# Gated cross-attention layers on eight cores: GpSimd's move of the own scores placed before the key blocks, and five expert weight loads placed seven tiles apart

**Trace summary.** One profiled execution on the slowest core, in us unless ns is written; L12 is line 12 of the kernel. 1 busy time (PEld: TensorE's weight loads), 2 busy tenths in 40 slices (PEclk: granted clock), 3 DMA queues, 4 the chain that ended last, 5 costly groups with the idle time before them and its releaser, 6 DMA issues.

```text
span 688.7 us, 16790 instructions; the slowest of 8 cores (672.7 to 688.7 us)
## 1 busy us (share of the span) xinstructions
PE 633.9 (92%) x6742; PEld 474.8 (69%) x6742; DVE 445.4 (65%) x853; ACT 464.9 (68%) x621; POOL 516.1 (75%) x345
## 2 busy tenths in 40 slices
PE   4899999997989999999999887999999988689988
PEld 4457776675667768777766655787787677667878
DVE  5787665664565765665788755456567865789934
ACT  3797776776767665775976665657776877556642
POOL 6589889786878876996898687769997735558820
PEclk9999999999999999999999999999999999969997
DMA  8689999999999998999999999999999992352000
GB/s 245 186 169 187 208 234 192 216 220 195 204 201 228 241 207 177 237 242 189 223 211 232 234 203 187 235 200 265 232 218 212 202 197 95 76 136 91 2 1 4
DMA packets 370477, 128.04 MB, mean 186 GB/s; under 512 B 354432, under 2 KB 360928, under 8 KB 370016
## 3 DMA queue, kind: packets, MB, share of 16 engines
q1 hardware_dynamic: 358304, 105.20, 84.3%
q10 hardware_dynamic: 12096, 21.77, 12.8%
HBM read 36.43 MB, written 0.11 MB: 53 GB/s over the span
## 4 chain that ended last, share of the span: by engine, by line
PE 52%; DMA 13%; DVE 9%; POOL 9%; issue 8%; SPq 5%; ACT 4%; POOLq 0%; DVEq 0%; ACTq 0%
PE ps L775 17%; PE ps L636 7%; PE ps L638 7%; PE ps L637 7%; DMA W<-third_probabilities 6%; DMA W<-work 4%; PE ps L976 3%; SPq L426 3%; POOL third_probabilities L584 2%; SPq L428 2%; POOL work L584 2%; DVE tile_score_maxima L1442 2%; PE ps L1021 2%; PE ps L954 2%; POOL W L584 2%
## 5 line engine op out<-in xcount | busy, mean ns | idle before, releaser
L1442 DVE TENSOR_REDUCE tile_score_maxima<-ps 128x1 f32<-128x1500 f32 x112 | 192.5, 1718 | 143.5 <-PE ps L638 143.5
L775 PE MATMUL ps<-context_rows,W 128*128 128x128 bf16 (+1 forms) x2688 | 250.7, 220 | 20.0 <-DMA W<-work 8.0
L775 PEld LDWEIGHTS ps<-context_rows,W 128*128 128x128 bf16 (+1 forms) x2688 | 210.4, 96 | 30.7 <-issue 16.3
L775 PE MATMUL ps<-context_rows_low,W 128*128 128x128 bf16 x1344 | 164.4, 217 | 0.0
L1127 ACT ACTIVATE work<-ps,minus_maxima 128x1500 f32<-128x1500 f32 x75 | 113.3, 1510 | 60.2 <-DVE minus_maxima L1449 60.2
L584 POOL TENSOR_TENSOR work<-work 128x1500 bf16<-128x1500 f32 x38 | 116.1, 3055 | 34.5 <-ACT work L1137 29.5
L584 POOL TENSOR_TENSOR third_probabilities<-third_probabilities 128x1500 bf16<-128x1500 f32 x37 | 112.4, 3038 | 37.2 <-ACT third_probabilities L1137 30.3
L775 PEld LDWEIGHTS ps<-context_rows_low,W 128*128 128x128 bf16 x1344 | 129.7, 96 | 5.5 <-issue 1.4
L584 POOL TENSOR_TENSOR W<-work,x_rows 128x1500 bf16<-128x1500 f32 x37 | 112.7, 3046 | 25.8 <-ACT x_rows L1137 19.6
L636 PE MATMUL ps<-context_T,queries_outputs 128*128 128x500 bf16 x336 | 129.0, 384 | 1.8 <-DVE rcol L1507 1.6
L638 PE MATMUL ps<-context_T,queries_outputs 128*128 128x500 bf16 x336 | 128.7, 383 | 0.0
(11 more groups left out here) (277 smaller groups left out, 928.1 us busy)
## 6 DMA issues: line engine op xcount, KB each, us to landing
context_rows<-in_ctx_rows ACTq DMA_DIRECT2D x42, 256.0 KB, 4.0
context_T<-in_ctx_T ACTq DMA_DIRECT2D x42, 250.0 KB, 4.3
W<-in_W SPq DMA_DIRECT2D x3, 768.0 KB, 8.0
M_N_split<-in_V SPq DMA_DIRECT2D x1, 2048.0 KB, 10.7
context_rows<-in_ctx_rows SPq DMA_DIRECT2D x6, 256.0 KB, 8.3
context_T<-in_ctx_T SPq DMA_DIRECT2D x6, 250.0 KB, 7.4
queries_outputs<-M_N_split SPq DMA_DIRECT2D x32, 46.9 KB, 2.1
W<-in_W SPq DMA_DIRECT2D x5, 256.0 KB, 4.6
```

The costliest lines, as they stand in the source:

```text
L775: last = pe.matmul(outputs_of(tau), v[0:n, a, c, :], cx_part(b % 2, low, slice(C * c, C * (c + 1)))[0:n], start=a + c + low == 0, stop=a = ...
L1442: dve.tensor_reduce(m_raw[:, tau % 4:tau % 4 + 1], scores_of(tau), mybir.AxisListType.XY, ALU.max, negate=True).then_inc(sem("m_raw"), 1)
```

**Timings so far.**

| | before |
|---|---|
| time, median of 2 runs | 689.66 us (686.89 to 692.44) |
| the profiled execution | 690.42 us |
| its span, slowest core (core 7) | 688.7 us |
| spans of all cores | 672.7 to 688.7 us |
| busy: TensorE, VectorE, ScalarE, GpSimd | 633.9, 445.4, 464.9, 516.1 us |
| DMA over the span | 128.04 MB, mean 186 GB/s |
| the five early W1 loads | 256.0 KB each, issued at 370.4 to 392.7 us, median 4.6 us from issue to landing |

**Reference program.**

```python
x = x + tanh(g_xattn[0]) * xattn0(layernorm(x), ctx, ctx)        # 16 heads, softmax over 1500 keys
x = x + tanh(g_ffn[0]) * ffn0(layernorm(x))
x = x + tanh(g_xattn[1]) * xattn1(layernorm(x), ctx, ctx, mask)  # 16 heads of 8
x = x + tanh(g_ffn[1]) * ffn1(layernorm(x))

def ffn0(x, Wg, W1, b1, W2, b2):          # the expert chooses its tokens
    xt = x.reshape(n, h)                  # n = 896, h = 128, 8 experts, k = 224
    S = sigmoid(xt @ Wg).T
    G, I = top_k(S, k)                    # per expert, over all 896 tokens
    ex = xt[I]
    hid = gelu(einsum('ekh,ehf->ekf', ex, W1) + b1[:, None, :])
    out = (einsum('ekf,efh->ekh', hid, W2) + b2[:, None, :]) * G[..., None]
    return zeros_like(xt).at[I.reshape(-1)].add(out.reshape(-1, h)).reshape(b, l, h)
```

**Modification.** Two constants are changed and one condition follows them. GpSimd's move of the own scores is done ahead of the first of the twelve key and value items (0) instead of ahead of the fourth (3). The first five loads of expert weights (experts 0, 1, 2, 3, 7) are issued by SyncE behind the transposes of tiles 52, 59, 66, 73 and 80, instead of 70, 71, 72, 73 and 74. Their waits and sizes are as before.

```diff
-W_AT, W1_EARLY = 70, (0, 1, 2, 3, 7)
+W1_EARLY = {52: 0, 59: 1, 66: 2, 73: 3, 80: 7}
...
-OWN_MOVE = 3
+OWN_MOVE = 0
...
-                if tau == W_AT:
+                if tau in W1_EARLY:
                     sp.wait_ge(sem("fold_lo"), 8)
                     sp.wait_ge(sem("ob_mm"), 1)
-                if 0 <= tau - W_AT < len(W1_EARLY):
-                    e = W1_EARLY[tau - W_AT]
+                    e = W1_EARLY[tau]
                     sp.dma_start(W1[:, e], W1_d[:, e]).then_inc(sem("ld_W1"), 16)
```

**Forecast.** The prediction took TensorE to set the pace in the softmax part and a chain through VectorE in the expert part. Spread loads 4 us plus move 4 us gave 8 us off 689.7, so 681.5 us, range 674 to 688.

**Effect.** New time over old: 0.9943, so faster.

The kernel after takes 683.26 us (median of 43 runs, beside 687.12 us for the kernel before, the median of 42 on the same chips). The ratio is 0.9943, with a 95% interval of 0.9922 to 0.9963: 0.57%, or 3.9 us, faster. That is the forecast direction and inside the forecast range, with half of the forecast gain of 8 us. The ratios in this document leave out executions in which the cores of a die ran at a lower clock, and those over 1.5% above the fastest of their kernel, and both profiled executions in this table are of the latter kind.

A forecast was written before the change was run, and what follows sets the result against it.

The forecast's parts named there:

- The move in front: Expert part: GpSimd's earlier move lets VectorE start counting about 6 us earlier, of which about 4 us reach the end.
- The spread loads: Softmax part: putting each load on a tile fetching no context recovers 4 us, between 1 and 8, of TensorE's 9.3 us idle.
- the mask copies: Expert part: six copies, 2.84 us, hold VectorE until 592.68 us before; after, it could take gate rows near 588.7.

**Why the prediction was half right.**

**The move in front: right in mechanism, and nearly in size.** The prediction took 4 us for it: VectorE would count 6 us earlier, and 2 of them would be lost because TensorE reaches the gates' matmuls no sooner than 14.5 us behind the own scores. In the traces counting begins 6.1 us earlier on every core (1.22 instead of 7.35 us behind the own scores), the norm behind the experts 3.1 to 3.6 us earlier, and the last instruction of VectorE 3.9 us earlier (108.7 instead of 112.6 us, mean of eight cores). With the move alone that stretch was 109.1 us, 3.5 us shorter, and the mean of the cores' spans fell by 3.5 us, from 675.2 to 671.7 us. This is the main cause of the measured 3.9 us (0.9943 of the time before, 0.9922 to 0.9963): GpSimd's move of the own scores no longer keeps VectorE from counting, and counting was on the path to the end.

**The spread loads: wrong for the slowest core, which is the metric.** The prediction credited 4 us, half of 9.3 us of TensorE's idle time between 360 and 430 us, on the ground that it came from five loads in a row colliding with context loads. With the loads spread and the move left where it was, the ratio was 1.0001 (0.9967 to 1.0035). Three things were mis-sized in that step:

- Core 7, from which the idle time was read, had 9.5 us of it; the mean of the eight cores was 7.0 us, and 5.8 us in another execution with the loads in a row.
- 2.1 us (3.0 us on core 7) were waits for VectorE's scaled outputs, in the tiles in which it also computes sigmoids. With none of the loads in the softmax part 2.1 us of them stood unchanged.
- Most of the rest did come from the loads, but spreading did not remove their waits. With all five left out of the softmax part (and the move in front) the time was 0.985 of before (0.9805 to 0.9893), and the waits for transposes were 0.5 us per core. In a row there were 5.5 and 4.2 us of such waits in two executions, seven tiles apart 5.4, 4.9 and 3.95 us in three, most of them at 417 to 434 us instead of 383 to 403 us. So the sum of the waits stayed as it was on the tiles that fetch no context. Whether the distance or the choice of tiles mattered was not tried apart.

Nor did the DMA rate single out the stretch of the five loads: on core 7 it was 222 GB/s in the 35 us ahead of it, 227 GB/s in it and 199 GB/s behind it.

The last load alone gave 1.2 us of waits, the first four alone 1.6 us, all five 4.0 to 5.4 us. So the waits do not add up load by load. One reading is that they come when the transposes have fallen behind by more than the tiles in flight can cover. It fits these numbers, but no run shows the lag itself building up.

That the time fell inside the forecast range says little for this step: the range of 674 to 688 us also held the kernel without any gain, at 687.12 us. And the forecast time of 681.5 us is closer to 683.26 us than the gain of 8 us is to 3.9 us, because the kernel before came out at 687.12 us instead of the 689.7 us that the sum began from. That is luck.

**Said of other terms.** The prediction had the mask copies at their old 2.84 us. They took 6.3 to 6.7 us in every kernel with the move in front, where they run while GpSimd splits, and 2.84 us in both kernels without it, where GpSimd is idle. With copies of 2 columns the norm began 18.67 us behind the own scores instead of 19.2 to 19.65 us, so this took 0.5 to 1.0 us of the gain. It did not take more, since TensorE's gates come at 15 us anyway. The prediction also priced idle time by its length alone: a wait of 4.86 us was followed by some 5 us at a granted clock of 0.50, which cost an estimated 2.5 us again.

**Open.** With the loads spread and the move left in place, the mean of the cores' spans fell by 2.7 us (standard error 0.4), so the step may be right in part for the average core, but the slowest core, which is the metric, stayed at 679.7 against 680.3 us. The slowest core lies 7.2 us above the mean there, and 5.1 us before. Neither where the 2.7 us come from nor why the cores scatter more is shown. Nor is the product of the two parts' ratios (0.9968) told apart from the ratio of both together, as the intervals overlap.

**What to carry to other kernels.**

An idle stretch beside some loads shows that they meet, not that another order would part them: look whether the queue they share has spare time anywhere nearby, read the idle time from all cores, and take out first what another engine causes. In a chain over several engines, the gain of an earlier start ends where the next engine arrives; here 6.1 us became 3.1 to 3.6 us, and two rows of the trace of before told so. And look first for a load that can go past the busy stretch: with only expert 7's load moved behind the last transposes the mean of the cores' spans was 8.4 us below the kernel before, and the time 0.984 of before (0.974 to 0.995, from three executions of five; the other two, at 685.1 and 686.0 us, had one long core each).

**What the runs showed of the hardware.**

VectorE's mask copies (107x1500, bf16) and GpSimd's splits slow each other. Six copies took 2.84 us with GpSimd idle and 6.26 to 6.73 us beside its splits, which went from 0.60 to between 0.75 and 0.93 us and from 1.14 to 1.32 us; with copies of 2 columns the splits were at 0.60 to 0.65 and 1.15 us. VectorE's seven counts (128x896 f32, with an accumulator output) took 1.14 us each beside the same splits, which stayed at 0.60 and 1.14 us. The Trainium skill, page "SBUF — State Buffer", section "Who interferes with whom", says that a VectorE copy in a two-port mode takes the port pair that GpSimd also needs, for the whole instruction, and that a tensor_scalar that also writes its accumulator does not. By the times above the traces agree on which instructions are slowed; they don't show who holds the ports.

TensorE's granted clock fell to 0.50 (1.2 GHz) while it stood still for 4.86 us and was back at 1.00 some 5 us after work had resumed. On another core (core 0 of the kernel after) a wait of 5.34 us was followed by the same level for about 4 us.
